# Layer 2's integer cross-attention: three of four probability tiles turned by DMA, odd units rounded by GpSimd, every bias on VectorE

## The edit

Unit u is now transposed by DMA unless u is a multiple of four, so 96 units instead of 64 go through the sync queue, and TensorE transposes and ScalarE copies 32 instead of 64. GpSimd rounds the odd units and VectorE the even ones. VectorE makes the bias of every unit. The score, value and exp instructions, the rings and the order of units stay as they are; GpSimd's eight additions come behind its roundings.

```diff
@@ -2007,20 +2007,39 @@
 
 
         units, lag = TILES * heads, 7
-        names = ("scores", "max_taken", "bias_by_dve", "bias_by_act", "exp", "rounded", "turned", "turned_copied", "added", "row")
-        scores, max_taken, bias_by_dve, bias_by_act, exp, rounded, turned_, turned_copied, added, row_done = (
+        names = ("scores", "max_taken", "bias", "exp", "rounded_by_dve", "rounded_by_pool", "turned", "turned_copied",
+                 "added", "row")
+        (scores, max_taken, bias_ready, exp, rounded_by_dve, rounded_by_pool, turned_, turned_copied, added, row_done) = (
             k.sem("l2x_" + n) for n in names)
         turned_into = [k.sem(f"l2x_turned_into{n}") for n in range(3)]
         score_banks = lambda u: k.psum[:, 2 * (u % 3):2 * (u % 3) + 2, :]
-        by_dma = lambda u: u % 2 == 1
+        by_dma = lambda u: u % 4 != 0
         pT_of = lambda u: pT[:, u % 2, u // 2 % 3, :, :]
 
         def wait_for_landed(eng, u):
-            eng.wait_ge(turned_into[u // 2 % 3], 16 * (u // 6 + 1))
+            eng.wait_ge(turned_into[u % 4 - 1], 16 * (u // 4 + 1))
+
+        def wait_for_free(eng, u):
+            if u >= 4 and by_dma(u):
+                wait_for_landed(eng, u - 4)
+            elif u >= 4:
+                eng.wait_ge(turned_, u // 4)
+
+        by_pool = lambda u: u % 2 == 1
+
+        def wait_for_rounded(eng, u):
+            eng.wait_ge(rounded_by_pool if by_pool(u) else rounded_by_dve, u // 2 + 1)
+
+        def round_off(eng, u):
+            return eng.tensor_scalar(whole[:, u % 4, :], e[:, u % 3, :], ROUND, -ROUND, ALU.add, ALU.add)
 
         with nc.Block("l2x_attention") as block:
             @block.gpsimd
             def _(pool):
+                for u in range(1, units, 2):
+                    pool.wait_ge(exp, u + 1)
+                    wait_for_free(pool, u)
+                    round_off(nc.gpsimd, u).then_inc(rounded_by_pool, 1)
                 bias_into_residual(k, bp)
 
             @block.tensor
@@ -2038,9 +2057,9 @@
                         last.then_inc(scores, 1)
                     if 4 <= i < units + 4 and not by_dma(i - 4):
                         u = i - 4
-                        pe.wait_ge(rounded, u + 1)
-                        if u >= 2:
-                            pe.wait_ge(turned_copied, u // 2)
+                        wait_for_rounded(pe, u)
+                        if u >= 4:
+                            pe.wait_ge(turned_copied, u // 4)
                         for c in range(TILES):
                             last = nc.tensor.transpose(k.bank(6).bitcast(BF16)[:, c * P:(c + 1) * P],
                                                        whole[:, u % 4, c * P:(c + 1) * P], k.identity_bf[:, :])
@@ -2051,7 +2070,7 @@
                         if by_dma(u):
                             wait_for_landed(pe, u)
                         else:
-                            pe.wait_ge(turned_copied, u // 2 + 1)
+                            pe.wait_ge(turned_copied, u // 4 + 1)
                         if h == 0 and tile:
                             pe.wait_ge(row_done, tile)
                         for c in range(TILES):
@@ -2068,20 +2087,15 @@
                             dve.wait_ge(exp, i - 3)
                         nc.vector.tensor_reduce(mx[:, i % 4, 0:1], score_banks(i), AX.XY, ALU.max,
                                                 negate=True).then_inc(max_taken, 1)
-                    if 2 <= i < units + 2:
+                    if 2 <= i < units + 2 and not by_pool(i - 2):
                         u = i - 2
                         dve.wait_ge(exp, u + 1)
-                        if u >= 4:
-                            if by_dma(u):
-                                wait_for_landed(dve, u - 4)
-                            else:
-                                dve.wait_ge(turned_, u // 2 - 1)
-                        nc.vector.tensor_scalar(whole[:, u % 4, :], e[:, u % 3, :], ROUND, -ROUND,
-                                                ALU.add, ALU.add).then_inc(rounded, 1)
-                    if i < units and not by_dma(i):
+                        wait_for_free(dve, u)
+                        round_off(nc.vector, u).then_inc(rounded_by_dve, 1)
+                    if i < units:
                         dve.wait_ge(max_taken, i + 1)
                         nc.vector.tensor_scalar(mx[:, i % 4, 1:2], mx[:, i % 4, 0:1], q_s[:, i:i + 1], LOG_255,
-                                                ALU.mult, ALU.add).then_inc(bias_by_dve, 1)
+                                                ALU.mult, ALU.add).then_inc(bias_ready, 1)
                     if i >= lag and (i - lag + 2) % heads == 0:
                         tile = (i - lag + 2) // heads - 1
                         dve.wait_ge(added, heads * (tile + 1))
@@ -2098,15 +2112,9 @@
                 for i in range(units + 4):
                     if i < units:
                         tile, h = divmod(i, heads)
-                        if by_dma(i):
-                            act.wait_ge(max_taken, i + 1)
-                            nc.scalar.activation(mx[:, i % 4, 1:2], mx[:, i % 4, 0:1], ACT.Copy, bias=LOG_255,
-                                                 scale=q_s[:, i:i + 1]).then_inc(bias_by_act, 1)
-                            act.wait_ge(bias_by_act, i // 2 + 1)
-                        else:
-                            act.wait_ge(bias_by_dve, i // 2 + 1)
+                        act.wait_ge(bias_ready, i + 1)
                         if i >= 3:
-                            act.wait_ge(rounded, i - 2)
+                            wait_for_rounded(act, i - 3)
                         if h == 0 and tile >= 2:
                             act.wait_ge(row_done, tile - 1)
                         nc.scalar.activation(e[:, i % 3, :], score_banks(i).rearrange("p b t -> p (b t)"),
@@ -2114,7 +2122,7 @@
                                              accum_out=sums[:, tile % 2, h:h + 1]).then_inc(exp, 1)
                     if i >= 3 and i - 3 < units and not by_dma(i - 3):
                         u = i - 3
-                        act.wait_ge(turned_, u // 2 + 1)
+                        act.wait_ge(turned_, u // 4 + 1)
                         if u >= 6:
                             act.wait_ge(added, u - 5)
                         nc.scalar.activation(pT_of(u), k.bank(6).bitcast(BF16)
@@ -2122,11 +2130,12 @@
 
             @block.sync
             def _(sp):
-                for u in range(1, units, 2):
-                    sp.wait_ge(rounded, u + 1)
-                    if u >= 6:
-                        sp.wait_ge(added, u - 5)
-                    sp.dma_start(pT_of(u), whole[:, u % 4, :], transpose=True).then_inc(turned_into[u // 2 % 3], 16)
+                for u in range(units):
+                    if by_dma(u):
+                        wait_for_rounded(sp, u)
+                        if u >= 6:
+                            sp.wait_ge(added, u - 5)
+                        sp.dma_start(pT_of(u), whole[:, u % 4, :], transpose=True).then_inc(turned_into[u % 4 - 1], 16)
 
         project(k, "l2x_o_turned", DC * HALVES, turned(k, o),
                 lambda g, bank, eng, on_act: scaled(nc, on_act, oT[:, g // 2, half_of(g)[1]], bank,
```

## What the kernel has to compute

```python
def _fq_unsigned(x, axis):
    s = jnp.maximum(jnp.max(x, axis=axis, keepdims=True) / 255.0, 1e-08)
    return jnp.clip(jnp.round(x / s), 0.0, 255.0) * s      # (straight-through form left out)

def _L2_xattn_ref(x, cond, Wq, bq, Wkv, bkv, Wp, bp):      # 16 heads of 16
    ...                                                    # q: (H, 1024, 16), k, v: (H, 1024, 16)
    q, k, v = _fq_sym(q, axis=-1), _fq_sym(k, axis=-1), _fq_sym(v, axis=2)
    attn = jnp.einsum('bhqd,bhkd->bhqk', q, k)
    attn = jax.nn.softmax(attn.astype(jnp.float32), axis=-1)
    attn = _fq_unsigned(attn, axis=-1)
    out = jnp.einsum('bhqk,bhkd->bhqd', attn, v)
    out = jnp.transpose(out, (0, 2, 1, 3)).reshape(B, N, C)
    return out @ Wp + bp

x = _layernorm(x + _L2_xattn_ref(x, ctx_2048, ...), axis=-1)
```

## Where the time went without the edit

| | value |
|---|---|
| time, median of 3 runs (lowest to highest) | 1913.51 us (1913.28 to 1914.84) |
| the profiled execution: its own time, its span | 1912.4 us, 1910.6 us |
| the attention's loop in the trace | about 916.3 to 1155.6 us |
| 917 to 1154 us (237 us): VectorE busy | 234.17 us |
| ScalarE busy | 229.65 us |
| TensorE matmuls busy | 220.43 us |
| GpSimd busy | 3.45 us |
| granted TensorE clock in that stretch | 0.51 (1.0 is 2.4 GHz) |
| mean busy share of the DMA engines | 0.38 |

### Its profile

One profiled execution on the slowest core, in us unless ns is written; L12 is line 12 of the kernel. 1 busy time (PEld: TensorE's weight loads), 2 busy tenths in 40 slices (PEclk: granted clock), 3 DMA queues, 4 the chain that ended last, 5 costly groups with the idle time before them and its releaser, 6 DMA issues. The chain is left out here.

```text
span 1910.6 us, 25951 instructions
## 1 busy us (share of the span) xinstructions
PE 1513.5 (79%) x8419; PEld 920.0 (48%) x8419; DVE 1170.4 (61%) x2270; ACT 839.0 (44%) x1645; POOL 553.5 (29%) x578
## 2 busy tenths in 40 slices
PE   6899879987349577767899997899899878999900
PEld 4656634555134122235444445434566466888800
DVE  3537652245766899987999994444356544444334
ACT  2237521122645665634899992311265223333400
POOL 0110100211110799954100001011300514555376
PEclk9999979998669899998555556999999987999955
DMA  2010000010100000002233431000000006999933
GB/s 87 20 52 2 1 22 0 26 58 1 50 31 0 0 1 0 1 1 79 51 73 73 73 73 50 1 1 0 1 2 2 16 22 220 342 347 340 324 101 102
DMA packets 117813, 126.19 MB, mean 66 GB/s; under 512 B 75088, under 2 KB 93648, under 8 KB 116272
## 3 DMA queue, kind: packets, MB, share of 16 engines
q1 hardware_dynamic: 108512, 99.48, 17.0%
q0 software_dynamic: 9168, 25.05, 4.1%
HBM read 88.97 MB, written 18.74 MB: 56 GB/s over the span
## 5 line engine op out<-in xcount | busy, mean ns | idle before, releaser
L446 POOL TENSOR_TENSOR rstd<-var,minus_half 128x1 f32<-128x1 f32 x96 | 61.0, 636 | 729.0 <-DVE var L430 729.0
L1715 POOL TENSOR_TENSOR l_drive<-l_area,l_xpad 128x512 f32<-128x512 f32 x128 | 158.3, 1268 | 67.4 <-ACT l_xpad L1733 67.4
L1689 PE MATMUL psum<-l_drive,consts 128*128 128x512 f32 x256 | 135.7, 633 | 38.0 <-DVE l_drive L1780 37.9
L2112 ACT ACTIVATE l2x_rings<-psum,l2x_mx,l2x_q_s 128x1024 f32<-128x1024 f32 x128 | 154.2, 1205 | 7.9 <-DVE l2x_mx L2083 5.8
L2069 DVE TENSOR_REDUCE l2x_mx<-psum 128x1 f32<-128x1024 f32 x128 | 156.2, 1221 | 0.9 <-PE psum L2035 0.9
L1774 DVE TENSOR_TENSOR_SCAN l_state<-psum,l_drive 128x512 f32<-128x512 f32 x128 | 153.8, 1226 | 4.5 <-ACT psum L1746 4.5
L2587 POOL DMA_INDIRECT l3f_rows<-moe_rows,l3f_token_ids x127 | 120.7, 951 | 115.6 <-PE psum L2614 81.6
L2035 PE MATMUL psum<-l2x_kT,l2x_qT 48*128 48x512 bf16 x256 | 129.5, 610 | 13.9 <-ACT l2x_rings L2112 6.6
L2625 PE MATMUL psum<-l3f_xT,l3f_of_expert 128*96 128x128 f32 x1016 | 132.6, 274 | 0.0
L2672 DVE COPY l3f_xT<-psum 128x256 f32<-128x256 f32 x127 | 53.9, 425 | 125.4 <-PE psum L2614 125.1
L363 ACT ACTIVATE XT<-psum 128x256 f32<-128x256 f32 x88 | 33.8, 384 | 220.6 <-PE psum L398 220.6
(11 more groups left out here) (473 smaller groups left out, 3284.7 us busy)
## 6 DMA issues: line engine op xcount, KB each, us to landing
l3f_of_expert<-in_experts SPq DMA_DIRECT2D x127, 320.0 KB, 4.7
moe_out<-l3f_y_out SPq DMA_DIRECT2D x127, 128.0 KB, 4.9
arena<-in_pack SPq DMA_DIRECT2D x1, 3660.0 KB, 12.4
arena<-in_pack SPq DMA_DIRECT2D x1, 3277.0 KB, 10.3
arena<-in_pack SPq DMA_DIRECT2D x1, 2688.0 KB, 9.9
arena<-in_pack SPq DMA_DIRECT2D x1, 2303.0 KB, 8.7
l3f_rows<-moe_rows,l3f_token_ids POOLq DMA_INDIRECT x127, 5.3
arena<-in_pack SPq DMA_DIRECT2D x1, 1538.0 KB, 6.9
```

Source lines behind the costliest of these rows:

```text
L1689: nc.tensor.matmul(sum_bank(c), k.identity[:, :], drive[:, (4 * i + c) % 8, :], start=n == 0, stop=n == states - 1, skip_group_check=True) ...
L1715: nc.gpsimd.tensor_tensor(drive[:, (4 * i + c) % 8, :], dx[:, c, half * HALF:(half + 1) * HALF], b_copy[:, i % 2, :], ALU.mult).then_inc(d ...
L2112: nc.scalar.activation(e[:, i % 3, :], score_banks(i).rearrange("p b t -> p (b t)"), ACT.Exp, bias=mx[:, i % 4, 1:2], scale=q_s[:, i:i + 1 ...
```

## Timing with the edit

The kernel now needs 1.5% more time.

The changed kernel takes 1947.87 us (median of 9 runs) against 1913.42 us (10 runs). Four of those nine runs and one of those ten were slow as a whole, and no ratio here counts such runs, nor is the loop compared for the one kernel that was profiled in one (VectorE rounds in steps of two). The ratio is 1.0151, 95% interval 1.0129 to 1.0172, so the changed kernel is slower by about 29 us. The execution profiled has a span of 1941.2 us against 1910.6.

What follows compares the result with a forecast made beforehand. VectorE's issue was taken to bound the loop: 3.58 - 0.60 + 0.12 + 0.13 = 3.23 us a pair, 0.35 less, so 64 pairs save 22 us, less some 4 us for waits: 1895 us, range 1888 to 1965.

Steps and rivals of the forecast that it cites:

- the gain that was forecast: Attention's loop: a pair 0.35 us shorter, 22 us saved over 64 pairs, less some 4 us for waits; chance 0.56.
- VectorE sets the pace before, and its own work would shrink from 3.58 to 3.23 us per pair: Attention's loop: VectorE's issue fills 3.58 us per pair; one rounding less and a second bias leave 3.23 us.
- The price of the second bias: VectorE in the loop: a second bias per pair costs 0.12 us, plus about 0.13 us waiting for its maximum.
- GpSimd's rounding would take about 2.5 us and fit into a pair: GpSimd in the loop: rounding 1024 columns takes about 2.5 us, bounded by 3.4 us, and fits into 3.23 us.
- The two roundings might lock each other out: Loop: VectorE's and GpSimd's operations seem to exclude each other, as VectorE's first rounding took 1.04 us instead of 0.68.
- some 4 us for waits on GpSimd and on landed transposes together: Attention's loop: some 4 us taken off the 22 us saved, for waits on GpSimd and on landed transposes.
- the slower case: Loop: in half the pairs VectorE's rounding waits out GpSimd's 2.5 us, costing 80 us, ending near 1971; slower had 0.37.
- Exclusion goes by instructions: Loop: if GpSimd gets in first, VectorE's rounding waits out its whole 2.5 us rounding.

Runs made afterwards that it cites:

- VectorE rounds in steps of two: Against the changed kernel, VectorE's rounding of the even units walks the same 1024 columns in steps of two; ratio to the kernel before 1.0107 (1.0034 to 1.0180).

## Review

### Why the prediction was wrong

The kernel was forecast 18 us faster and is about 29 us slower, 1.0151 times the time before (1.0129 to 1.0172). The main cause is GpSimd's rounding of the odd units: it needs 3.63 us by itself, as much as VectorE's whole pair of units took before (3.58 us), and in the order chosen it collides with VectorE's rounding in 51 of 64 pairs, which makes a steady pair 4.03 us. With only the order on VectorE changed, so that the two roundings hardly collided, the attention's loop went from 261.7 to 241.1 us, against 239.3 before the change. So the 3.63 us took away the gain that was forecast, and the order in which the two collide accounts for 20.6 of the 22.4 us by which the loop is longer than before.

Point by point:

- *VectorE sets the pace before, and its own work would shrink from 3.58 to 3.23 us per pair.* That held. In the changed kernel a pair of 4.03 us holds 0.80 us in which VectorE's rounding (1.40 us from start to the next start instead of 0.60) waits; what is left is 3.23 us. The price of the second bias, 0.12 us a pair, was right too: with every rounding back on VectorE and the rest of the change kept, the loop took 247.0 us, 7.7 us more than before for 64 pairs.

- *GpSimd's rounding would take about 2.5 us and fit into a pair.* This is the first step that failed. It took 3.63 us, above even the 3.4 us that scaling GpSimd's 0.85 us for 256 columns by the columns had given as a bound. That alone made the forecast gain impossible: with VectorE's roundings left out, so that VectorE had nearly a microsecond to spare in each pair, every GpSimd rounding still took 3.63 us and the loop 243.7 us. The plain cast of 1024 columns in 1.04 us was no guide to a two-constant operation of the same width. The Trainium skill, page GPSIMD Engine Reference, section 3.1, gives about 2.6 cycles per element for a two-input operation and 1.8 at best; an estimate from the former at that page's 1.2 GHz is 2.2 us for 1024 columns of such an operation. The trace of this one, with one input and two constants, is far above it: 3.63 us.

- *The two roundings might lock each other out.* This is the second step that failed: that they do was right, and the size was wrong. The forecast took off some 4 us for waits on GpSimd and on landed transposes together; the order on VectorE alone turned out to be worth 20.6 us. As the slower case it had a wait of a whole GpSimd rounding in half of the pairs, 1971 us. In fact VectorE's rounding was held up in 51 of the 64 pairs, in 45 of them by about 0.80 us, mostly having begun some 3.1 us into GpSimd's; and 47 of GpSimd's roundings took 4.05 us instead of 3.63, held up in turn by 0.42 us while VectorE's finished. Since GpSimd stood back to back, those 0.42 us went into every such pair. The last 12 pairs of the changed kernel's own trace are the counter-example: there VectorE's rounding began 1.5 to 2.6 us into GpSimd's, was never held up, and a pair took about 3.6 us. It isn't only a matter of GpSimd being full: with GpSimd rounding one unit of four and idle half of the time, the loop was still 253.5 us, since VectorE's rounding met the last part of GpSimd's.

- *Exclusion goes by instructions.* The forecast assumed so, and the runs refute it: VectorE's roundings begun 1.0 to 2.0 us into a GpSimd rounding took 0.69 us, and GpSimd's stayed at 3.63. The Trainium skill, page SBUF — State Buffer, section Who interferes with whom, says that a VectorE operation in a mode with two ports and a GpSimd operation contend, that whoever issues first has the shared ports for the whole instruction, and that a row maximum never contends. The trace agrees on who contends (the maxima stayed at 1.21 us) and not on the length: the measured exclusion covers about the first 0.9 and the last 0.9 us of GpSimd's 3.63. No run here varied what the two share, so why it is these two stretches stays open.

- *Left out of the sum: the end of the loop.* Behind the last maximum the loop takes 11.8 us instead of 7.3, since the last odd unit goes through GpSimd's 3.63 us and then a transpose by DMA. All kernels in which GpSimd rounds show it (11.2 to 12.8 us); with VectorE rounding everything it is 8.1 us.

- *The denser transposes by DMA.* They cost little: the loop with three of four units turned by DMA and all roundings on VectorE has VectorE busy for 179.8 of 180 us and no wait of VectorE for a landed transpose. In the change itself GpSimd waited four times for one, 2.4 us in all.

The loop explains 22.4 us. About 8 us of the profiled execution lie behind it, in stages that are the same code. There the granted TensorE clock differs at the same place of the program. Two windows at the same place of the program, 22 us apart, in the kernel before (first) and in the changed one; the columns are the window and its length in us, busy time and count of PE, PEld, DVE, ACT and POOL, then the granted clock, the share of the DMA engines and GB/s:

```profile
1396.00:1406.00 10.00, 10.00 (x106) 6.83 (x105) 6.82 (x12) 6.85 (x17) 0.00 (x0) 1.00 0.01 2
```

```profile
1418.00:1428.00 10.00, 10.00 (x66) 6.15 (x64) 4.74 (x9) 4.43 (x11) 0.00 (x0) 0.64 0.00 1
```

The clock is at its upper level of 2.4 GHz in the one and partly at its lower of 1.2 GHz in the other. Why the upper level came later there was not tried, and that the change causes it isn't shown; the changed kernel's own runs scatter by as much (those that enter the ratio took 1935 to 1948 us).

### What to carry to other kernels

Before an elementwise operation goes from VectorE to GpSimd, measure that very operation at its own width: here it was 3.63 us against VectorE's 0.69, and an engine that needs 3.63 us for half of the units can't serve a loop of 3.58 us a pair. If both engines work on SBUF in such a loop, look at where in the other's instruction each begins: moving one instruction in VectorE's order was worth 20.6 us here, with the same work. And count the new engine's latency once more at the end of the loop.

### What the runs showed of the hardware that was not expected

- VectorE's rounding (128x1024, f32 to bf16) and GpSimd's exclude each other in two stretches at the edges of GpSimd's 3.63 us, not throughout. Counted from GpSimd's start, less the delay that VectorE's earlier rounding had given it there (0.42 us in a steady pair of the change): begun 0.4 to 0.7 us in, VectorE's ended 1.58 us in; begun 1.0 to 2.0 us in, neither was held up (0.69 and 3.63 us); begun 2.1 to 2.6 us in, GpSimd's grew and ended 0.89 us after VectorE's; begun 2.7 us in or later, VectorE's waited and ended 0.55 us after GpSimd's. The same 0.55 us stand in the kernel before, where VectorE's first rounding ended at 921.00 us and GpSimd's additions at 920.45.
- VectorE's rounding in steps of two elements took 0.73 us at least, against 0.68 for the plain walk, and contended with GpSimd in the same way.
